# Down stage: a 64-row product made a 128-row one, and the work around it shared out anew

## The chip, the cores and the metric

The kernel runs on one core of one Trainium2 chip. The metric is the device time of one execution in microseconds (us). The engines are TensorE (PE in the profile; its weight loads are PEld), VectorE (DVE), ScalarE (ACT), GpSimd (POOL) and SyncE (SP), which here issues transfers.

## What is computed

A cross-attention block and then a quantised feed-forward block, over 32 batches of 128 tokens with 256 channels. Only the second block matters here:

```python
x = x + xattn(layernorm(x), ctx, ...)
def ffn(x, clip_x, clip_down, w_gate, w_up, w_down):      # hidden width 704
    xq = act_fake_quant(x, clip_x)            # round(x/scale), clip to -128..127, times scale
    h  = act_fake_quant(silu(xq @ q(w_gate).T) * (xq @ q(w_up).T), clip_down)
    return h @ q(w_down).T
x = x + ffn(layernorm(x), ...)
```

The scale of an activation comes from the largest absolute value of the whole tensor. So all of h must exist before any of it can be rounded, and the down product is a stage of its own at the end. Its contraction over 704 is five chunks of 128 rows and one of 64.

## The kernel before

All instruction streams are written out by hand, one per engine, and semaphores order them: an engine waits until a semaphore has a count. There is no planner. Three stages follow each other: attention with both layer norms (to some 258 us), gate and up products with the maximum of h (262 to 312 us), and the **down stage** (from 314.7 us), which the change is about.

The 32 batches are taken as 8 groups (NG) of 4 batches, GT = 512 tokens. h lies in SBUF with its hidden index on the partitions: `Hb[:, g, m, :]` for chunks m = 0 to 4, f32. Chunk 5 has only 64 rows (LASTM), so two groups share one tile `Hb5[:, g // 2, :]`: an even group has partitions 0 to 63, an odd one 64 to 127. `hidden(g, m)` names these.

In the down stage group g goes through these steps:

- **Rounding** to int16 with the scale `hs`: ScalarE writes `h16[g % 2]` (L925), five chunks of 128x512 a group; for an even g also `h165` (L928), which holds chunk 5 of two groups. Group 0 and part of group 1 are shared with VectorE (L919, L1438, L1456). ScalarE counts `act_h1`. It waits until VectorE has clipped group g - 2 (`dve_hq`).
- **Clipping** to bf16: VectorE, `clip_h` (L1426): chunk 5 of this group alone, on 64 partitions, into `hq5` (L1429), then the other five chunks in one instruction into `hq[g % 2]` (L1430), which counts `dve_hq`.
- **The down product**: TensorE, L717 to L734. A group has two halves of two token tiles. Per tile five products `hq x wdT` of 128 rows (L731) and one of 64 rows (L732), into half a PSUM bank. A finished half counts `pe_y`. A bank is written again when its scaling two groups before is done.
- **Scaling** out of PSUM: VectorE, `scale_y` (L1444), by the row `wdrow`, into `y[g % 2][half]` (L1449, 128x512 f32). It waits for the product and for the output transfer that last read this y.
- **The sum with X**: for half 0 on GpSimd (L1050), for half 1 on VectorE (L1472). Group 7 is all VectorE's (L1476, L1483).
- **The output**: SyncE sends each half, 256 KB, after its sum (L391).

VectorE's loop (L1458) sets the order of its part: round g clips group g + 1, scales both halves of group g, and adds X to half 1. So the clip that TensorE needs for group g + 1 stands behind the scalings and the sum of group g - 1. On GpSimd nothing but its sums runs in this stage.

Of the kernel before, what the change touches and what calls it, by code (L numbers as in the profile page):

```python
# [16 lines left out]
BF16 = mybir.dt.bfloat16  # L17
# [80 lines left out]
def xattn_ffn(nc, x, ctxT, Wq, Wk, Wv, Wo, vectors, w_gate, w_up, w_down, consts, out):  # L98
    with ExitStack() as stack:
        def sb(name, shape, dt=F32):  # L100
            return stack.enter_context(nc.sbuf_tensor(name, shape, dt))
# [28 lines left out]
        wgT = sb("wgT", [P, KC, M6 * P], BF16)  # L130
        wuT = sb("wuT", [P, KC, M6 * P], BF16)
        wdT = sb("wdT", [P, M6, C], BF16)
        wscale = sb("wscale", [P, 3, M6])
        winv = sb("winv", [P, 3, M6])
        small = sb("small", [P, 16])
# [94 lines left out]
        h16 = [sb(f"h16{k}", [P, 5, GT], I16) for k in range(2)]  # L230
        h165 = sb("h165", [P, GT], I16)
        hq = [sb(f"hq{k}", [P, 5, GT], BF16) for k in range(2)]
        hq5 = sb("hq5", [P, GT], BF16)
        y = [[sb(f"y{k}{h}", [P, 2, C]) for h in range(2)] for k in range(2)]


# [91 lines left out]
            eng.matmul(ps_o[:, 256:256 + P], ones[:, :], spread_diag[:, :], start=True, stop=True) \  # L328
               .then_inc(s["pe_small"], 1)

        NINIT = 9
        NCONST = 6

        @block.sync
        def _(eng):
            def load_x(b):

                wait(eng, s[f"x{b.par}_in"], (b - 2).pair_count(16, 16))
                eng.dma_start(b.of(X), b.rows(x).rearrange("o t c -> t o c")).then_inc(s[f"x{b.par}_in"], 16)

            def load_wo():

                rows = Wo.rearrange("(c k v e d) n -> c e v d k n", c=2, k=2, v=2, e=2)
                for c in range(2):
                    for e in range(2):
                        for v in range(2):
                            at = 64 * c + 32 * e + 16 * v
                            eng.dma_start(wo[at:at + 16, :, :], rows[c, e, v]).then_inc(s["wo_in"], 16)

            def load_ctx(b):  # L350

                wait(eng, s["pe_v"], (b - 2).count())
                src = b.rows(ctxT)
                eng.dma_start(ctx[b.par][:, 0:1, :], src[:, 0:P, :].rearrange("o c t -> c o t")) \
                   .then_inc(s[f"ctx{b.par}_in"], 16)
                eng.dma_start(ctx[b.par][0:CK2, 1:2, :], src[:, P:CK, :].rearrange("o c t -> c o t")) \
                   .then_inc(s[f"ctx{b.par}_in"], 16)

            def step(b):
                if b.i is None and b.c < 0:  # L360
                    return
                if (b + 6).there():
                    load_x(b + 6)
                if (b + 2).there():
                    load_ctx(b + 2)

                if b.i is None and b.c == 0:
                    gate_or_up_load(eng, w_up, wu_f, "wu_in")
                if b.i is None and b.c == 1:
                    load_wo()  # L370
                if b.i is None and b.c == 2:
                    down_load(eng)

            load_x(Ix(0))
            load_ctx(Ix(0))
            load_x(Ix(1))
            load_ctx(Ix(1))
            for b in (2, 3, 4):
                load_x(Ix(b))
            gate_or_up_load(eng, w_gate, wg_f, "wg_in")  # L380
            load_x(Ix(5))
            batch_steps(step)

            for g in range(NG):
                for half in range(2):
                    if (g, half) == (NG - 1, 1):
                        break
                    added = "dve_res" if half or g == NG - 1 else "pool_y"
                    eng.wait_ge(s[added], NG if g == NG - 1 else g + 1)
                    at = G * g + 2 * half  # L390
                    eng.dma_start(out[at:at + 2].rearrange("o t c -> t o c"),  # L391
                                  y[g % 2][half][:, :, :]).then_inc(s[f"out{g % 2}_done"], 16)


            for t in range(2):
                eng.wait_ge(s["dve_res"], NG + 1 + t)
                eng.dma_start(out[B - 2 + t], y[(NG - 1) % 2][1][:, t, :]).then_inc(s[f"out{(NG - 1) % 2}_done"], 16)

            for par in range(2):
                eng.wait_ge(s[f"out{par}_done"], 32 * (NG // 2) + 16 * par)  # L400

        @block.tensor
        def _(eng):
# [310 lines left out]
            spread_max(eng, 2)  # L714
            keep_busy_between(BANK_C, wgT, 6)

            for g in range(NG):  # L717
                rows = slice(LASTM * (g % 2), LASTM * (g % 2) + LASTM)
                for half in range(2):
                    eng.wait_ge(s["dve_hq"], half + 1 if g == 0 else g + 2)  # L720
                    wait(eng, s["dve_y"], 2 * (g - 2) + half + 1)
                    bank = ps_up[1 + half] if g % 2 else ps_gate[half]
                    for t in range(2):
                        tok = slice((2 * half + t) * P, (2 * half + t + 1) * P)
                        to = bank[:, t * C:(t + 1) * C]
                        if (g, half, t) == (NG - 1, 1, 1):

                            eng.wait_ge(s["dve_y"], 2 * NG - 3)
                            to = ps_gate[0][:, 0:C]
                        for m in range(5):  # L730
                            eng.matmul(to, hq[g % 2][:, m, tok], wdT[:, m, :], start=(m == 0), stop=False)  # L731
                        mm = eng.matmul(to, hq5[rows, tok], wdT[rows, 5, :], start=False, stop=True)  # L732
                        if t == 1 or (g, half) == (NG - 1, 1):
                            mm.then_inc(s["pe_y"], 1)  # L734

        @block.scalar
        def _(eng):
# [110 lines left out]
            def last_batches():  # L848
                b = Ix(LATE)
                copy_weights(0)  # L850
                copy_weights(1)
                negative(b, 0)
                negative(b, 1)
                exps(b, 0)

                eng.wait_ge(s["dve_neg"], 2)
                tiles = pT[b.par][:, 2:4, :]
                eng.activation(tiles, tiles, ACT.Exp).then_inc(s["act_exp"], 1)
                eng.activation(small[:, 8:9], round_sb[:, 0:1], ACT.Silu)
                for piece in range(2, 6):  # L860
                    copy_weights(piece)

            batch_steps(steps)
            last_batches()
# [56 lines left out]
            for g in range(1, NG):  # L921
                wait(eng, s["dve_hq"], g if g > 1 else 0)

                for m in range(3 if g == 1 else 5):
                    act = eng.activation(h16[g % 2][:, m, :], Hb[:, g, m, :], ACT.Copy, scale=hs[:, m:m + 1])  # L925
                if g % 2 == 0:
                    eng.wait_ge(s["dve_hq"], g + 1)
                    act = eng.activation(h165[:, :], hidden(g, 5), ACT.Copy, scale=hs[:, 5:6])  # L928
                act.then_inc(s["act_h1"], 1)

        @block.gpsimd
        def _(eng):
            fills = [(ones[:, :], 1.0), (vaug[0][:, :, :], 1.0), (eps_sb[:, :], EPS), (minus_half[:, :], -0.5),
                     (vaug[1][:, :, :], 1.0), (round_sb[:, 0:1], ROUND), (round_sb[:, 1:2], 0.0), (HMAX[:, :, :], 0.0),
                     (shifts[:, :], 0.0)]
            for dst, value in fills:
                eng.memset(dst, value).then_inc(s["pool_init"], 1)
# [107 lines left out]
                        clip_x(g + 2)  # L1045

            for g in range(NG - 1):
                eng.wait_ge(s["dve_y"], 2 * g + 1)
                yb = y[g % 2][0][:, :, :]
                eng.tensor_tensor(yb, yb, X[:, G * g:G * g + 2, :], ALU.add).then_inc(s["pool_y"], 1)  # L1050

        @block.vector
        def _(eng):
# [371 lines left out]

            def clip_h(g, tok):  # L1426

                rows = slice(LASTM * (g % 2), LASTM * (g % 2) + LASTM)
                eng.tensor_scalar(hq5[rows, tok], h165[rows, tok], QMAX, -QMAX - 1, ALU.min, ALU.max)  # L1429
                eng.tensor_scalar(hq[g % 2][:, :, tok], h16[g % 2][:, :, tok], QMAX, -QMAX - 1, ALU.min, ALU.max) \  # L1430
                   .then_inc(s["dve_hq"], 1)

# [25 lines left out]
            for g in range(NG):  # L1458
                if g + 1 < NG:
                    eng.wait_ge(s["act_h1"], g + 3)  # L1460
                    wait(eng, s["pe_y"], 2 * g)
                    if g == 0:
                        eng.wait_ge(s["dve_h16"], 8)
                    clip_h(g + 1, slice(0, GT))
                if g == 0:
                    small_step(eng.tensor_scalar(wdrow[:, :], ps_t[1][:, 0:C], small[:, 4:5], None, ALU.mult))
                scale_y(g, 0)
                if g < NG - 1:
                    scale_y(g, 1)
                    eng.wait_ge(s["dve_y"], 2 * g + 2)  # L1470
                    yb = y[g % 2][1][:, :, :]
                    eng.tensor_tensor(yb, yb, X[:, G * g + 2:G * g + 4, :], ALU.add).then_inc(s["dve_res"], 1)  # L1472

            eng.wait_ge(s["dve_y"], 2 * NG - 1)
            yb = y[(NG - 1) % 2][0][:, :, :]
# [50 lines left out]
```

## Time and profile before

| | us |
|---|---|
| Median of 3 runs (351.59 to 352.89) | 351.83 |
| The profiled execution | 351.5 |
| Its span, first to last instruction | 349.7 |
| Busy in the span: PE / DVE / ACT / POOL | 326.1 / 314.8 / 276.2 / 250.3 |
| Window 314 to 346, busy: PE / DVE / ACT / POOL | 30.10 / 29.49 / 24.56 / 8.90 |

Durations and sums are of the one profiled execution. "Span" is what the profile sees; some 1.8 us of the device time lie outside it. An idle engine costs something only if it is on the path that sets the end, which the chain of waits shows. In rows below, `[2.39 <-DVE y L1449]` is idle time of the engine before the instruction, and what ended it.

### The profile page before, as it was taken

To read this page: it belongs to the slowest core of one execution; us is meant where nothing else is said; L and a number is where in the kernel's file an instruction comes from. 1 tells how busy PE (TensorE), PEld (TensorE's weight loads), DVE (VectorE), ACT (ScalarE), POOL (GpSimd) and SP (SyncE) were. 2 spreads that over 40 slices of the span, in tenths; PEclk is the share of its full clock that TensorE was granted. 3 is DMA by queue.
4 is the path that set the end of the run, shared out by engine and by line. 5 is a ranking of instruction groups with operands and counts; after the bars stand their busy time and mean duration, and the time that the engine had idled before them with its cause. 6 is when DMAs were issued, how large, how long until landed. Compare 5 with 4: busy or idle time off the path is not lost.

```text
span 349.7 us, 10841 instructions
## 1 busy us (share of the span) xinstructions
PE 326.1 (93%) x3999; PEld 244.1 (70%) x3999; DVE 314.8 (90%) x623; ACT 276.2 (79%) x522; POOL 250.3 (72%) x423
## 2 busy tenths in 40 slices
PE   8789999999999899999999999999969999987995
PEld 5667887877888678888888888886734444443553
DVE  3689999999999999999899999999985999988897
ACT  3388878798888898888888888887828999839980
POOL 4855688998889799898989899966535777541341
PEclk9999999999999999999999999999989999998999
DMA  6545101110101101001111000000000000000535
GB/s 181 153 130 146 31 26 42 41 31 26 30 29 38 43 29 31 29 28 38 47 28 29 28 24 15 14 13 2 2 0 2 1 3 0 0 3 0 176 126 180
DMA packets 19760, 15.71 MB, mean 45 GB/s; under 512 B 2426, under 2 KB 19452, under 8 KB 19708
## 3 DMA queue, kind: packets, MB, share of 16 engines
q1 hardware_dynamic: 18704, 14.16, 13.5%
q10 hardware_dynamic: 1004, 0.86, 0.8%
q8 instruction: 32, 0.52, 0.6%
q14 instruction: 20, 0.16, 0.2%
HBM read 10.82 MB, written 4.19 MB: 43 GB/s over the span
## 4 chain that ended last, share of the span: by engine, by line
PE 57%; DVE 23%; issue 10%; ACT 7%; DMA 1%; DVEq 0%; POOL 0%; ACTq 0%; POOLq 0%
PE ps_g L535 6%; PE ps_s L506 6%; PE ps_g L555 6%; PE ps_g L455 6%; DVE mx L1061 5%; PE ps_s L488 4%; PE ps_g L439 4%; PE ps_g L441 3%; PE ps_g L466 3%; PE ps_g L467 3%; PE ps_g L407 3%; PE ps_g L670 2%; PE ps_g L731 2%; DVE qa L1086 2%; ACT Hb L885 2%
## 5 line engine op out<-in xcount | busy, mean ns | idle before, releaser
L754 ACT ACTIVATE pT<-ps_g 128x512 f32<-128x512 f32 x126 | 65.1, 604 | 22.8 <-PE ps_g L535 22.7
L1061 DVE TENSOR_REDUCE mx<-ps_s 128x16 f32<-128x2048 f32 x32 | 73.3, 2289 | 4.1 <-PE ps_s L506 3.5
L760 ACT ACTIVATE pT<-pT 128x1024 f32<-128x1024 f32 x63 | 67.4, 1070 | 0.0
L952 POOL TENSOR_SCALAR pT<-pT 128x1024 f32<-128x1024 f32 x31 | 32.3, 1041 | 18.0 <-ACT pT L760 16.6
L535 PE MATMUL ps_g<-qa,ka 32*128 32x128 f32 x1024 | 37.6, 282 | 3.1 <-issue 2.3
L535 PEld LDWEIGHTS ps_g<-qa,ka 32*128 32x128 f32 x1024 | 32.2, 186 | 9.0 <-issue 8.9
L506 PE MATMUL ps_s<-km,qT 32*128 32x256 f32 x512 | 34.6, 379 | 3.3 <-ACT xhT L795 2.5
L455 PE MATMUL ps_g<-xhT,wq 128*128 128x128 f32 x256 | 33.9, 275 | 0.6 <-ACT xhT L795 0.6
L555 PE MATMUL ps_g<-pT,vaug 128*32 128x128 f32 x992 | 33.5, 276 | 0.0
L944 POOL TENSOR_TENSOR ka<-km,spare_row 128x512 f32<-128x512 f32 x32 | 33.5, 1046 | 0.0
L488 PE MATMUL ps_s<-wo,attnT 128*128 128x256 f32 x124 | 32.0, 381 | 0.8 <-DVE attnT L1158 0.8
L1043 POOL TENSOR_TENSOR Hb<-Hb,upc 128x512 f32<-128x512 f32 x20 | 25.3, 1272 | 10.1 <-ACT upc L892 10.1
L555 PEld LDWEIGHTS ps_g<-pT,vaug 128*32 128x32 f32 x992 | 25.2, 109 | 10.1 <-ACT pT L754 9.9
L455 PEld LDWEIGHTS ps_g<-xhT,wq 128*128 128x128 f32 x256 | 31.1, 191 | 0.8 <-issue 0.8
L982 POOL TENSOR_TENSOR attn<-o,rc 128x256 f32<-128x256 f32 x31 | 19.6, 632 | 16.4 <-DVE rc L1151 16.4
L789 ACT ACTIVATE km<-ps_g,evenodd 128x256 f32<-128x256 f32 x64 | 26.9, 472 | 4.1 <-PE ps_g L441 4.1
L1086 DVE SCALAR_TENSOR_TENSOR qa<-qT,own_rows,ps_s 128x256 f32<-128x256 f32 x64 | 26.0, 447 | 4.3 <-PE ps_s L517 4.2
L439 PE MATMUL ps_g<-ctx,wk 128*128 128x128 f32 x128 | 28.4, 304 | 0.3 <-ACT pT L754 0.3
L992 POOL TENSOR_TENSOR rstd<-vareps,minus_half 128x1 f32<-128x1 f32 x30 | 28.0, 932 | 0.0
L506 PEld LDWEIGHTS ps_s<-km,qT 32*128 32x128 f32 x512 | 24.6, 186 | 4.4 <-issue 3.3
L885 ACT ACTIVATE Hb<-ps_g,gate_scale 128x512 f32<-128x512 f32 x40 | 27.0, 703 | 0.9 <-PE ps_g L670 0.7
L1367 DVE TENSOR_REDUCE HMAX<-Hb 128x1 f32<-128x512 f32 (+2 forms) x24 | 26.2, 1123 | 0.7
(179 smaller groups left out, 808.1 us busy)
## 6 DMA issues: line engine op xcount, KB each, us to landing
X<-in_x SPq DMA_DIRECT2D x32, 128.0 KB, 2.3
out<-y SPq DMA_DIRECT2D x15, 256.0 KB, 2.4
ctx<-in_ctxT SPq DMA_DIRECT2D x32, 64.0 KB, 1.8
ctx<-in_ctxT SPq DMA_DIRECT2D x32, 32.0 KB, 2.0
wd_f<-in_w_down SPq DMA_DIRECT2D x1, 704.0 KB, 4.3
wg_f<-in_w_gate SPq DMA_DIRECT2D x1, 640.0 KB, 4.3
wu_f<-in_w_up SPq DMA_DIRECT2D x1, 640.0 KB, 4.5
wq<-in_Wq ACTq DMA_DIRECT2D x1, 256.0 KB, 4.3
```

What stands on the lines that cost most here:

```text
L439: eng.matmul(BANK_B[:, c * P:(c + 1) * P], wk[:, 0, c * P:(c + 1) * P], ctx[n.par][:, 0, :], start=True, stop=False)
L455: mm = eng.matmul(BANK_C[:, c * P:(c + 1) * P], wq[:, k, c * P:(c + 1) * P], xhT[:, k, :], start=(k == 0), stop=(k == KC - 1))
L488: mm = eng.matmul(bank[:, 0:C], attnT[:, k, :], wo[:, k, :], start=(k == 0), stop=(k == KC - 1))
L506: mm = eng.matmul(ps_s[:, w, 2 * c * P:2 * (c + 1) * P], qT[b.par][rows, c, :], km[b.par][rows, c, :, :].rearrange("p e t -> p (e t)"), st ...
L535: mm = eng.matmul(bank[:, j * P:(j + 1) * P], ka[b.par][rows, c, e, :], qa[rows, c, e, :], start=True, stop=True)
L555: mm = eng.matmul(strips[32 * j:32 * j + 32, w // 2, w % 2], vaug[m.par][:, head(w, j), :], pT[m.par][:, w, j * P:(j + 1) * P].rearrange(" ...
L754: eng.activation(pT[b.par][:, w, :], STRIPS[w], ACT.Relu, scale=-1.0).then_inc(s["act_neg"], 1)
L760: eng.activation(tiles, tiles, ACT.Exp, scale=-1.0).then_inc(s["act_exp"], 1)
L885: eng.activation(hidden(g, m), ps_gate[i % 2][:, :], ACT.Silu, scale=gate_scale[:, m:m + 1]) \
L944: eng.tensor_tensor(ka[n.par][:, :, :, :], km[n.par][:, :, :, :], row, ALU.add).then_inc(s["pool_ka"], 1)
L1061: eng.tensor_reduce(mx[:, :, :], ps_s[:, :, :].rearrange("p w (j t) -> p w j t", j=4), AX.X, ALU.max).then_inc(s["dve_max"], 1)
L1086: rows = eng.scalar_tensor_tensor(out=qa[:, :, e, :], in0=qT[b.par][:, :, :], scalar=own_rows[:, e:e + 1], in1=shift, op0=ALU.mult, op1=AL ...
```

## The change

The last product of a tile now takes all 128 partitions. `hq5` holds chunk 5 of both groups of a pair, and there are two of it, one for each parity of pairs; it is clipped once a pair. The other operand is a new tile `wd5` with two versions of the last 64 rows of the weights: in one the lower half holds them and the upper is zero, in the other the reverse. GpSimd fills it with zeros at the start, and ScalarE copies the two halves in once `wdT` is there, at the end of the attention stage. GpSimd makes the sums with X of both halves of groups 0 to 6. ScalarE rounds four chunks instead of five for groups 2 to 7. VectorE rounds chunk 4 of group g + 2 at the end of round g, and waits for that (`dve_h16`) before it clips. The semaphore counts on SyncE follow.

```diff
@@ -130,6 +130,9 @@
         wgT = sb("wgT", [P, KC, M6 * P], BF16)
         wuT = sb("wuT", [P, KC, M6 * P], BF16)
         wdT = sb("wdT", [P, M6, C], BF16)
+
+
+        wd5 = sb("wd5", [P, 2, C], BF16)
         wscale = sb("wscale", [P, 3, M6])
         winv = sb("winv", [P, 3, M6])
         small = sb("small", [P, 16])
@@ -230,7 +233,7 @@
         h16 = [sb(f"h16{k}", [P, 5, GT], I16) for k in range(2)]
         h165 = sb("h165", [P, GT], I16)
         hq = [sb(f"hq{k}", [P, 5, GT], BF16) for k in range(2)]
-        hq5 = sb("hq5", [P, GT], BF16)
+        hq5 = [sb(f"hq5{k}", [P, GT], BF16) for k in range(2)]
         y = [[sb(f"y{k}{h}", [P, 2, C]) for h in range(2)] for k in range(2)]
 
 
@@ -328,7 +331,7 @@
             eng.matmul(ps_o[:, 256:256 + P], ones[:, :], spread_diag[:, :], start=True, stop=True) \
                .then_inc(s["pe_small"], 1)
 
-        NINIT = 9
+        NINIT = 10
         NCONST = 6
 
         @block.sync
@@ -385,15 +388,17 @@
                 for half in range(2):
                     if (g, half) == (NG - 1, 1):
                         break
-                    added = "dve_res" if half or g == NG - 1 else "pool_y"
-                    eng.wait_ge(s[added], NG if g == NG - 1 else g + 1)
+                    if g == NG - 1:
+                        eng.wait_ge(s["dve_res"], 1)
+                    else:
+                        eng.wait_ge(s["pool_y"], 2 * g + half + 1)
                     at = G * g + 2 * half
                     eng.dma_start(out[at:at + 2].rearrange("o t c -> t o c"),
                                   y[g % 2][half][:, :, :]).then_inc(s[f"out{g % 2}_done"], 16)
 
 
             for t in range(2):
-                eng.wait_ge(s["dve_res"], NG + 1 + t)
+                eng.wait_ge(s["dve_res"], 2 + t)
                 eng.dma_start(out[B - 2 + t], y[(NG - 1) % 2][1][:, t, :]).then_inc(s[f"out{(NG - 1) % 2}_done"], 16)
 
             for par in range(2):
@@ -714,8 +719,8 @@
             spread_max(eng, 2)
             keep_busy_between(BANK_C, wgT, 6)
 
+            eng.wait_ge(s["act_misc"], 2)
             for g in range(NG):
-                rows = slice(LASTM * (g % 2), LASTM * (g % 2) + LASTM)
                 for half in range(2):
                     eng.wait_ge(s["dve_hq"], half + 1 if g == 0 else g + 2)
                     wait(eng, s["dve_y"], 2 * (g - 2) + half + 1)
@@ -729,7 +734,7 @@
                             to = ps_gate[0][:, 0:C]
                         for m in range(5):
                             eng.matmul(to, hq[g % 2][:, m, tok], wdT[:, m, :], start=(m == 0), stop=False)
-                        mm = eng.matmul(to, hq5[rows, tok], wdT[rows, 5, :], start=False, stop=True)
+                        mm = eng.matmul(to, hq5[g // 2 % 2][:, tok], wd5[:, g % 2, :], start=False, stop=True)
                         if t == 1 or (g, half) == (NG - 1, 1):
                             mm.then_inc(s["pe_y"], 1)
 
@@ -859,6 +864,10 @@
                 eng.activation(small[:, 8:9], round_sb[:, 0:1], ACT.Silu)
                 for piece in range(2, 6):
                     copy_weights(piece)
+                eng.wait_ge(s["act_wT"], 6)
+                eng.wait_ge(s["pool_init"], NINIT)
+                eng.copy(wd5[0:LASTM, 0, :], wdT[0:LASTM, 5, :])
+                eng.copy(wd5[LASTM:, 1, :], wdT[LASTM:, 5, :]).then_inc(s["act_misc"], 1)
 
             batch_steps(steps)
             last_batches()
@@ -921,7 +930,7 @@
             for g in range(1, NG):
                 wait(eng, s["dve_hq"], g if g > 1 else 0)
 
-                for m in range(3 if g == 1 else 5):
+                for m in range(3 if g == 1 else 4):
                     act = eng.activation(h16[g % 2][:, m, :], Hb[:, g, m, :], ACT.Copy, scale=hs[:, m:m + 1])
                 if g % 2 == 0:
                     eng.wait_ge(s["dve_hq"], g + 1)
@@ -931,7 +940,7 @@
         @block.gpsimd
         def _(eng):
             fills = [(ones[:, :], 1.0), (vaug[0][:, :, :], 1.0), (eps_sb[:, :], EPS), (minus_half[:, :], -0.5),
-                     (vaug[1][:, :, :], 1.0), (round_sb[:, 0:1], ROUND), (round_sb[:, 1:2], 0.0), (HMAX[:, :, :], 0.0),
+                     (vaug[1][:, :, :], 1.0), (round_sb[:, 0:1], ROUND), (round_sb[:, 1:2], 0.0), (HMAX[:, :, :], 0.0), (wd5[:, :, :], 0.0),
                      (shifts[:, :], 0.0)]
             for dst, value in fills:
                 eng.memset(dst, value).then_inc(s["pool_init"], 1)
@@ -1045,9 +1054,10 @@
                         clip_x(g + 2)
 
             for g in range(NG - 1):
-                eng.wait_ge(s["dve_y"], 2 * g + 1)
-                yb = y[g % 2][0][:, :, :]
-                eng.tensor_tensor(yb, yb, X[:, G * g:G * g + 2, :], ALU.add).then_inc(s["pool_y"], 1)
+                for half in range(2):
+                    eng.wait_ge(s["dve_y"], 2 * g + half + 1)
+                    yb, at = y[g % 2][half][:, :, :], G * g + 2 * half
+                    eng.tensor_tensor(yb, yb, X[:, at:at + 2, :], ALU.add).then_inc(s["pool_y"], 1)
 
         @block.vector
         def _(eng):
@@ -1425,8 +1435,8 @@
 
             def clip_h(g, tok):
 
-                rows = slice(LASTM * (g % 2), LASTM * (g % 2) + LASTM)
-                eng.tensor_scalar(hq5[rows, tok], h165[rows, tok], QMAX, -QMAX - 1, ALU.min, ALU.max)
+                if g % 2 == 0:
+                    eng.tensor_scalar(hq5[g // 2 % 2][:, tok], h165[:, tok], QMAX, -QMAX - 1, ALU.min, ALU.max)
                 eng.tensor_scalar(hq[g % 2][:, :, tok], h16[g % 2][:, :, tok], QMAX, -QMAX - 1, ALU.min, ALU.max) \
                    .then_inc(s["dve_hq"], 1)
 
@@ -1459,17 +1469,17 @@
                 if g + 1 < NG:
                     eng.wait_ge(s["act_h1"], g + 3)
                     wait(eng, s["pe_y"], 2 * g)
-                    if g == 0:
-                        eng.wait_ge(s["dve_h16"], 8)
+                    eng.wait_ge(s["dve_h16"], 8 + g)
                     clip_h(g + 1, slice(0, GT))
                 if g == 0:
                     small_step(eng.tensor_scalar(wdrow[:, :], ps_t[1][:, 0:C], small[:, 4:5], None, ALU.mult))
                 scale_y(g, 0)
                 if g < NG - 1:
                     scale_y(g, 1)
-                    eng.wait_ge(s["dve_y"], 2 * g + 2)
-                    yb = y[g % 2][1][:, :, :]
-                    eng.tensor_tensor(yb, yb, X[:, G * g + 2:G * g + 4, :], ALU.add).then_inc(s["dve_res"], 1)
+                if g + 2 < NG:
+
+                    eng.tensor_scalar(h16[g % 2][:, 4, :], hidden(g + 2, 4), hs[:, 4:5], None, ALU.mult) \
+                       .then_inc(s["dve_h16"], 1)
 
             eng.wait_ge(s["dve_y"], 2 * NG - 1)
             yb = y[(NG - 1) % 2][0][:, :, :]
```
## Rows read from the trace of the kernel before

**Rows 1.** The page, part 4: shares of the span in the chain of waits.
```profile
PE 57%; DVE 23%; issue 10%; ACT 7%; DMA 1%; DVEq 0%; POOL 0%; ACTq 0%; POOLq 0%
```
**Rows 2.** Timeline of TensorE, down stage: start us, length us, engine, line, operation, count.
```profile
318.83 1.25 PE L731 MATMUL ps_g<-wdT,hq 128*128 128x256 bf16 x5
...
325.15 0.72 PE L731 MATMUL ps_g<-wdT,hq 128*128 128x256 bf16 x5
325.80 0.28 PE L732 MATMUL ps_g<-wdT,hq 64*128 64x256 bf16 x1
326.01 0.72 PE L731 MATMUL ps_g<-wdT,hq 128*128 128x256 bf16 x5
```
**Rows 3.** Timeline of VectorE: a late round of its loop, then the end.
```profile
340.97 0.29 DVE L1429 TENSOR_SCALAR hq<-h 64x512 bf16<-64x512 int16 x1
341.27 0.83 DVE L1430 TENSOR_SCALAR hq<-h 128x2560 bf16<-128x2560 int16 x1
342.01 1.28 DVE L1449 TENSOR_TENSOR y<-ps_g,wdrow 128x512 f32<-128x512 f32 x2
343.33 1.27 DVE L1472 TENSOR_TENSOR y<-y,X 128x512 f32<-128x512 f32 x1
...
345.23 0.69 DVE L1476 TENSOR_TENSOR y<-y,X 128x512 f32<-128x512 f32 x1
...
347.08 0.42 DVE L1483 TENSOR_TENSOR y<-y,X 128x256 f32<-128x256 f32 x1
```
**Rows 4.** Timeline of GpSimd, down stage: the first and the last of seven sums.
```profile
321.49 1.27 POOL L1050 TENSOR_TENSOR y<-y,X 128x512 f32<-128x512 f32 x1 [10.89 <-DVE y L1449]
...
342.78 1.27 POOL L1050 TENSOR_TENSOR y<-y,X 128x512 f32<-128x512 f32 x1 [2.39 <-DVE y L1449]
```
**Rows 5.** Timeline of VectorE: the start of its loop.
```profile
319.16 0.29 DVE L1429 TENSOR_SCALAR hq<-h 64x512 bf16<-64x512 int16 x1
...
320.72 0.69 DVE L1449 TENSOR_TENSOR y<-ps_g,wdrow 128x512 f32<-128x512 f32 x1
```
**Rows 6.** Groups by line, 314 to 350 us: count, merged busy us, mean ns, idle before.
```profile
L925 ACT ACTIVATE h<-Hb,hs 128x512 int16<-128x512 f32 x33 | 20.6, 706 | 0.0
L731 PE MATMUL ps_s<-wdT,hq 128*128 128x256 bf16 x75 | 10.8, 275 | 0.0
L1472 DVE TENSOR_TENSOR y<-y,X 128x512 f32<-128x512 f32 x7 | 7.0, 1004 | 0.2
L1449 DVE TENSOR_TENSOR y<-ps_g,wdrow 128x512 f32<-128x512 f32 x8 | 5.4, 687 | 0.6 <-PE ps_g L732 0.6
L1456 DVE TENSOR_SCALAR h<-Hb,hs 128x512 int16<-128x512 f32 x2 | 0.9, 472 | 0.0
```
**Rows 7.** Timelines of VectorE and GpSimd in the attention stage, around two casts.
```profile
85.90 0.55 DVE L1226 CAST wg_q<-wg_i 128x1536 bf16<-128x1536 int16 x1
...
85.28 0.72 POOL L1010 TENSOR_TENSOR X<-X,vectors_sb 128x256 f32<-128x256 f32 x1
...
131.17 0.67 DVE L1226 CAST wu_q<-wu_i 128x1536 bf16<-128x1536 int16 x1
...
130.88 0.55 POOL L1003 TENSOR_SCALAR Z<-X,less,rstd 128x256 f32<-128x256 f32 x1
131.39 1.03 POOL L1010 TENSOR_TENSOR X<-X,vectors_sb 128x256 f32<-128x256 f32 x1
```
**Rows 8.** Timelines of GpSimd and ScalarE where the fill and the copies go.
```profile
4.10 0.19 POOL L963 TENSOR_TENSOR vareps<-mv,eps_sb 128x1 f32<-128x1 f32 x1 [1.78 <-DVE mv L1174]
...
261.05 0.72 ACT L870 ACTIVATE xs<-Z,small 128x512 int16<-128x512 f32 x1 [5.84 <-DVE small L1330]
```
**Rows 9.** The page, part 6: output transfers: count, KB each, us to landing.
```profile
out<-y SPq DMA_DIRECT2D x15, 256.0 KB, 2.4
```
**Rows 10.** Windows: us, busy of PE, PEld, DVE, ACT, POOL (count), clock, DMA.
```profile
314.00:318.00 4.00, 2.14 (x15) 1.05 (x13) 3.33 (x13) 3.33 (x8) 0.00 (x0) 0.99 0.00 0
318.00:320.00 2.00, 2.00 (x10) 0.79 (x7) 1.88 (x5) 2.00 (x4) 0.00 (x0) 0.50 0.00 0
```

## The prediction

> **What bounds the kernel now.** I read the chain of waits first, because the engines' busy shares are averages over two different stages. Over the whole span it is mostly TensorE, then VectorE [rows 1]. All that the diff touches on the path lies in the last stage, from 314.7 us on, so I read that stage's timeline engine by engine. Three engines run there almost without a gap:
> - TensorE: a tile of tokens is five 128-row products and one 64-row product. The five start at 325.15, the sixth at 325.80, the next tile at 326.01: 0.86 us a tile, 3.46 us a group of four tiles [rows 2]. Five full products take 0.65 us from first start to the start of what follows, where each step inside is 0.11 ((0.72 - 0.27)/4, with 0.27 for the last one's own duration [rows 6]). Six at that step make 0.65. So each switch to 64 rows and back costs 0.21 us a tile beyond a full product, 6.8 us over 32 tiles.
> - VectorE: the end of one round of its loop is in rows 3: clip of chunk 5 (0.29), clip of the other five (0.83), two scalings from PSUM, one sum with X. Each starts where the one before ends. I use t0 for the end of the first scaling of a round (GpSimd starts its sum 0.08 us behind it: 321.41 and 321.49 [rows 4, 5]). t0 of round 0 is 321.41 and of round 6 it is 342.78 - 0.08 = 342.70. Six rounds take 21.29 us, 3.55 each.
> - ScalarE: 33 roundings with 20.6 us of merged busy time, 0.62 us each, 5 or 6 in a group: 3.4 us a group [rows 6].
> So the stage is balanced: TensorE sets the end in its first half, VectorE (3.55 a group) in the second. A change must lower all three.
>
> **What the change does to each, by durations alone.** TensorE goes to 4 x 0.65 = 2.6 us a group. ScalarE loses chunk 4 from group 2 on: 4 or 5 roundings, 2.8 us a group. VectorE loses the sum (7 of 1.004 [rows 6]), loses the clip of chunk 5 in every second group, and gets the rounding of chunk 4 (0.47 alone, 0.9 for two merged, so some 0.4 behind another operation [rows 6]): 0.74 (clip, 341.27 to 342.01) + 1.4 (two scalings) + 0.4 = 2.6, and 0.2 to 0.3 more with chunk 5 [rows 3]. GpSimd goes from one sum of 1.27 us a group to two, 2.54 [rows 4].
>
> **The cost that those sums hide: one port for VectorE and GpSimd.** VectorE's sum with X takes 0.69 us when GpSimd is quiet (345.23) and 1.27 when it starts at 343.33 inside GpSimd's sum of 342.78 to 344.05: it ends 0.55 us behind that [rows 3, 4]. The scalings, one input in PSUM, are not stretched (0.69 throughout). The clip and the rounding never meet GpSimd in this stage now, so I take them from elsewhere. A cast from int16 to bf16 takes 0.55 alone and 0.67 when it starts at 131.17 inside a GpSimd operation of 130.88 to 131.43: it ends 0.41 behind it. And the GpSimd sum queued next, 0.72 alone, takes 1.03 and ends 0.58 behind the cast's end [rows 7]. So they exclude each other for a whole operation, who waits first goes first, and what remains after the wait is the duration less some 0.14.
> The Trainium skill (SBUF — State Buffer, section "Who interferes with whom") calls the pair an exclusive lock, held for the full instruction by whoever issues first, and counts tensor_scalar in the two-port modes among its takers. That it holds for exactly this clip and rounding no row here shows; the sum for a lock is the forecast below, without it the fourth rival.
>
> **The new round, from t0.** GpSimd's first sum: 0.08 to 1.35. Second scaling: to 0.70. Rounding of chunk 4 asks at 0.72, waits to 1.35, ends 1.35 + 0.29 = 1.64 (0.47 less its lead; 512 elements at the rate of the rows, between 0.26 and 0.33). GpSimd's second sum has been ready since 0.78 and is queued at the port; the clip may only start when the rounding is complete (it waits on dve_h16). So the second sum runs to 1.64 + 1.27 - 0.15 = 2.76. Clip: ends 2.76 + 0.69 = 3.45, or with chunk 5 ahead 2.76 + 0.14 + 0.74 = 3.64. Next t0 0.60 behind it (342.10 to 342.70 [rows 3, 4]). Rounds of 4.05 and 4.24 us, three of each from round 0 to 6: 24.87, against 21.29. For this price the bounds are 2.9 us a round (no lock; the fourth rival) and 4.7 (nothing overlaps: 2 x 1.27 + 0.47 + 0.83 + half of 0.29 + 0.69 for a scaling, which over six rounds would add 3.3 us, 358); I take 4.14, since both sides of the lock are measured.
>
> **The sum.** Start: clip of group 1 loses chunk 5, which takes 0.29 at 319.16; the first scaling stands behind it on the same engine (320.72, 0.69 [rows 5]), so t0 of round 0 comes 0.32 earlier, 321.09. t0 of round 6: 345.96, +3.26. End: GpSimd's two sums now lie at t0 + 0.08 to 2.60, so VectorE's last sum (L1476) waits for them and ends at 3.15; now it ends at 345.92 - 342.70 = 3.22 [rows 3]. From there the path is as it was, to 347.50 and the last transfer: -0.07. TensorE's last group starts 0.55 before t0 and needs 2.75: at 2.2, early enough. Total +3.2 us. The profiled execution, 351.5 (span 349.7), becomes 354.7; it lies 0.33 under the median of 351.83, so I predict 355.0.
>
> **What I cost at nothing.** The fill of wd5 on GpSimd stands where GpSimd then waits 1.78 us for VectorE [rows 8]; bare, below the 1.27 of a sum of that width. The two copies into wd5 on ScalarE lie ahead of a wait of 5.84 us; bare, each below the 0.71 of a rounding twice as wide [rows 6, 8]. TensorE's wait on act_misc is over 50 us later. ScalarE's roundings: 2.8 a group under 4.14. The output transfers are one semaphore count apart in the same order on SyncE's queue; each needs 2.4 us to land [rows 9], so y returns at t0 + 2.76 + 2.5 = 5.3, and is wanted at 8.29 - 0.69 = 7.6. h16 chunk 4 of a parity is free since its clip lies a round back.
>
> **Rivals.**
> 1. Low clock on top. With rounds of 4.14 TensorE is busy 2.65, 64%. It was busy 2.14 of 4.0 us at 314 to 318, and from 318 to 320 its clock was 0.50, 1.2 GHz; with waits of 1.5 us in each group that could come back [rows 10]. There five products take 1.25 instead of 0.72 [rows 2]: 6 x 0.21 x 4 = 5.0 us a group, 0.9 over the round, and 2.5 more if it meets the last group: 356 to 357.5. The Trainium skill (TensorE: Matmul & The Clock Gate, section "HAM oscillation — how this bites in real kernels") describes bursts between waits that each start cold. Against it: the gaps are short. 12%.
> 2. The clip slips in right behind the rounding, ahead of GpSimd's waiting sum. Then the port is never idle, but holds 2 x 1.26 + 0.29 + 0.69 + 0.1 = 3.6 a round, as long as now. t0 of round 6 at 342.6, the end as now: 351.7, no change. Against it: the semaphore between the two. 15%.
> 3. The forecast: both GpSimd sums are waited out, 355.0. 48%; its own range 353.3 to 356.5.
> 4. The other side: clip and rounding do not take the port, or GpSimd gets out of their way. Then a round is 2.7 on VectorE, 2.8 on ScalarE, and y decides: ready at t0 + 2.6, landed at 5.1, scaled again by 5.8, 2.9 a round. 6 x 2.9 brings t0 of round 6 to 338.5, and the end, with no sum to wait out, gains 0.9: 349.7 - 4.2 - 0.9 = 344.6, so 346.7. It decides as soon as a round is under 3.55. For it: three engines are relieved at once. 25%, with mixtures down to 349.
>
> **Numbers.** A measurement tells about 0.5% from no change here, 1.8 us. Faster: rival 4 and a little of 2, 0.27; same 0.13; slower 0.60 (forecast and rival 1). The range runs from 347.5, which leaves most of rival 4 out (17%), to 358, the bound of the price.
>
> **What would show it.** Right: GpSimd's sums in pairs, the second stretched to about 1.4; clips of 1.2 to 2 us that end 0.7 behind a GpSimd sum; rounds of 4.1; TensorE waiting 1.5 us a group for the clip (L1430 before), with its tile at 0.65; the chain through VectorE and GpSimd. Wrong: clips still at 0.83 beside a running GpSimd sum, or GpSimd's second sum behind the clip.

## The result, and the profile after

The changed kernel is slower: 354.69 us (median of 16 runs) against 351.44 (16 runs of the kernel before beside them), ratio 1.0098, 95% interval 1.008 to 1.0116. That is +3.4 us by the ratio and +3.25 by the medians, where +3.2 was forecast. The ratio leaves out one run of the kernel before that fell into a slower state (357.86 us).

The profiled execution took 353.26 us, its span 351.5. In it the down stage begins earlier, at 312.96 (start of the instruction that makes `hs`), where the kernel before had 314.41. Over all profiles of this study that start lies between 312.7 and 314.9, in no order that follows the edits, so I compare the stage alone, from the start of `hs` to the end of the span: 35.29 us before, 38.54 after, +3.25.

The page, part 4: shares of the span in the chain of waits (before in [rows 1]). VectorE's share grew from 23% to 27%, TensorE's fell from 57% to 53%.

```profile
PE 53%; DVE 27%; issue 11%; ACT 7%; POOL 1%; DVEq 1%; ACTq 0%; POOLq 0%
```

Timeline of the kernel after, VectorE, one round with the clip of a pair's chunk 5 and one without (start us, length us, engine, line, operation, count; before in [rows 3]):

```profile
338.04 1.14 DVE L1439 TENSOR_SCALAR hq<-h 128x512 bf16<-128x512 int16 x1
339.10 0.81 DVE L1440 TENSOR_SCALAR hq<-h 128x2560 bf16<-128x2560 int16 x1
339.84 1.28 DVE L1459 TENSOR_TENSOR y<-ps_s,wdrow 128x512 f32<-128x512 f32 x2
341.04 1.11 DVE L1481 TENSOR_SCALAR h<-Hb,hs 128x512 int16<-128x512 f32 x1
342.28 1.67 DVE L1440 TENSOR_SCALAR hq<-h 128x2560 bf16<-128x2560 int16 x1
343.87 1.27 DVE L1459 TENSOR_TENSOR y<-ps_g,wdrow 128x512 f32<-128x512 f32 x2
```

and GpSimd beside it (before in [rows 4]):

```profile
340.59 1.27 POOL L1060 TENSOR_TENSOR y<-y,X 128x512 f32<-128x512 f32 x1 [1.57 <-DVE y L1459]
341.82 1.44 POOL L1060 TENSOR_TENSOR y<-y,X 128x512 f32<-128x512 f32 x1
```

Read them together. GpSimd's first sum ends at 341.86; VectorE's rounding, issued at 341.04, ends at 342.15, 0.29 behind it. GpSimd's second sum ends at 343.26, 1.11 behind the rounding. The clip ends at 343.95, 0.69 behind the second sum. Each waits for the one before; 0.29, 1.12 and 0.69 were the forecast's figures, and the trace shows 0.29, 1.11 and 0.69.

Groups by line, 314 to 352 us (before in [rows 6]; the rounding's 1066 ns against 472 alone, the clip's 1182 against 0.83 us in [rows 3]):

```profile
L1060 POOL TENSOR_TENSOR y<-y,X 128x512 f32<-128x512 f32 x14 | 18.6, 1350 | 19.4 <-DVE y L1459 19.4
L1440 DVE TENSOR_SCALAR hq<-h 128x2560 bf16<-128x2560 int16 x7 | 8.3, 1182 | 0.5
L1481 DVE TENSOR_SCALAR h<-Hb,hs 128x512 int16<-128x512 f32 x6 | 6.4, 1066 | 0.0
L1439 DVE TENSOR_SCALAR hq<-h 128x512 bf16<-128x512 int16 x3 | 3.4, 1143 | 0.4
```

TensorE's timeline (before in [rows 2]): a tile takes 0.66 us (341.29 to 341.95) instead of 0.86, and from group 2 on each group waits for its clip.

```profile
341.29 0.71 PE L736 MATMUL ps_g<-wdT,hq 128*128 128x256 bf16 x5
341.84 0.27 PE L737 MATMUL ps_g<-wd,hq 128*128 128x256 bf16 x1
341.95 0.71 PE L736 MATMUL ps_g<-wdT,hq 128*128 128x256 bf16 x5
...
344.00 0.72 PE L736 MATMUL ps_s<-wdT,hq 128*128 128x256 bf16 x5 [1.24 <-DVE hq L1440]
```

Windows (us, busy of PE, PEld, DVE, ACT, POOL, then clock and DMA; before in [rows 10]): TensorE is busy 2.54 of 4.0 us, with a wait of 1.46 for a clip in this stretch, and its clock stays at 1.00, 2.4 GHz.

```profile
338.00:342.00 4.00, 2.54 (x24) 2.03 (x23) 3.96 (x5) 0.87 (x2) 2.43 (x3) 1.00 0.37 131
```

### The profile page after: what moved, and what is told of

The parts are those of the page before. It is cut to its first block, busy times and chain, and to the rows that moved or that the text cites. A ratio compares the mean times of both kernels' runs of the same rounds, so it can differ in the third digit from the quotient of the medians.

```text
span 351.5 us, 10835 instructions
## 1 busy us (share of the span) xinstructions
PE 318.1 (90%) x3992; PEld 245.0 (70%) x3999; DVE 319.1 (91%) x618; ACT 273.8 (78%) x518; POOL 260.9 (74%) x431
## 4 chain that ended last, share of the span: by engine, by line
PE 53%; DVE 27%; issue 11%; ACT 7%; POOL 1%; DVEq 1%; ACTq 0%; POOLq 0%
PE ps_g L540 6%; PE ps_s L511 6%; PE ps_g L560 6%; PE ps_g L460 6%; DVE mx L1071 5%; PE ps_s L493 4%; PE ps_g L444 4%; PE ps_g L446 3%; PE ps_g L471 3%; PE ps_g L472 3%; PE ps_g L675 2%; DVE y L1459 2%; DVE qa L1096 2%; PE ps_g L412 2%; DVE HMAX L1377 2%
## 5 line engine op out<-in xcount | busy, mean ns | idle before, releaser
L1060 POOL TENSOR_TENSOR y<-y,X 128x512 f32<-128x512 f32 x14 | 18.6, 1350 | 19.4 <-DVE y L1459 19.4
```

## The experiments

Three parts can be set one by one: **A** the 128-row product with `wd5` and the paired clip; **B** both sums with X on GpSimd; **C** chunk 4 rounded by VectorE. The change is A, B and C. Ratios are to the kernel before, run beside each; "stage" is as above, from the profiled execution, against 35.29; "round" is the mean distance of the first scalings of rounds 0 to 6. Of each edit only the main lines are shown, some of them shortened.

| kernel | ratio, 95% interval | stage us | round us |
|---|---|---|---|
| before | 1 | 35.29 | 3.55 |
| the change (A, B, C) | 1.0098 (1.0080 to 1.0116) | 38.54 | 4.15 |
| e1_ab: A, B | 1.0015 (0.9995 to 1.0035) | 35.59 | 3.49 |
| e2_a: A | 0.9942 (0.9921 to 0.9963) | 33.79 | 3.34 |
| e3_ac: A, C | 1.0069 (1.0045 to 1.0094) | 37.50 | 3.96 |
| e4_bc: B, C | 1.0107 (1.0083 to 1.0131) | 40.24 | 4.39 |
| e5_order: A, B, C, rounding moved | 1.0109 (1.0070 to 1.0148) | 38.74 | 3.94 (4.20 without the last) |
| e6_nosum: GpSimd's sums cut short | 0.9836 (0.9793 to 0.9878) | 29.83 | 2.80 |
| e7_best: A and three edits | 0.9955 (0.9934 to 0.9976) | 33.64 | 3.24 |
| e8_delay: A and two edits | 0.9972 (0.9953 to 0.9991) | 33.75 | 3.27 |

**e6_nosum** takes the suspected cause away.

```diff
-    eng.tensor_tensor(yb, yb, X[:, at:at + 2, :], ALU.add)
+    eng.tensor_tensor(yb[:, 0, 0:1], yb[:, 0, 0:1], X[:, at, 0:1], ALU.add)
```

> The changed kernel with GpSimd's fourteen sums with X cut to one column each (the rest of X is left out there). If the port is the whole cause: clips at 0.83 and roundings at 0.47, rounds of 2.8 to 2.9 with ScalarE as the bound, VectorE's last sum at 0.69 instead of 1.42: 346 us, ratio 0.983 to 0.986. Rival (VectorE's instructions are long by themselves, in the new shapes): rounds stay near 4.1, ratio 1.005 to 1.01.

Measured 345.47 us. Groups by line of this kernel: the same clip and the same rounding, same shapes, at 825 and 478 ns.

```profile
L1440 DVE TENSOR_SCALAR hq<-h 128x2560 bf16<-128x2560 int16 x7 | 5.8, 825 | 0.6
L1481 DVE TENSOR_SCALAR h<-Hb,hs 128x512 int16<-128x512 f32 x6 | 2.9, 478 | 0.0
L1486 DVE TENSOR_TENSOR y<-y,X 128x512 f32<-128x512 f32 x1 | 0.7, 692 | 0.0
```

So the stretching of VectorE is GpSimd's doing: without its sums a round takes 2.80. The waits of VectorE that are left behind the start of the stage are for TensorE, 0.7 us in all, and none for ScalarE, which the expectation named as the bound. The run does more than set the port free, though: each y is also ready for its transfer 1.1 to 1.6 us earlier, as a sum of one column takes 0.19 or 0.36 instead of 1.27 or 1.44. So 345.47 us is a bound from below for a change in which the two engines did not meet.

**e5_order** asks who goes first when VectorE has two such operations directly behind each other: the rounding stands behind the clip.

```diff
                     clip_h(g + 1, slice(0, GT))
+                if g + 2 < NG:
+                    eng.tensor_scalar(h16[g % 2][:, 4, :], hidden(g + 2, 4), ...)
```

> The changed kernel with VectorE's rounding of chunk 4 directly behind its clip instead of behind the second scaling; the same instructions. It tells who goes first at the port when VectorE's next operation follows with no wait for a semaphore. If GpSimd's waiting sum gets in between clip and rounding: clip asks at 0.72, ends 2.04, the second sum runs to 3.16, rounding to 3.45, next t0 at 4.05 or 4.24: no change against the changed kernel, 354.7, ratio to before 1.008 to 1.012. If VectorE keeps the port over both: clip and rounding end at 2.4, the second sum slides beside the next scalings, rounds of 3.5 to 3.6: 351, ratio 0.998 to 1.001.

No gain, as the first case said: ratio 1.0109 from four runs (the last round has no rounding and is short, but VectorE then waits 2.1 us for TensorE). Timelines of VectorE, GpSimd and TensorE:

```profile
333.15 1.52 DVE L1440 TENSOR_SCALAR hq<-h 128x2560 bf16<-128x2560 int16 x1
334.59 1.49 DVE L1475 TENSOR_SCALAR h<-Hb,hs 128x512 int16<-128x512 f32 x1
...
332.71 3.08 POOL L1060 TENSOR_TENSOR y<-y,X 128x512 f32<-128x512 f32 x2 [1.76 <-DVE y L1459]
...
340.03 1.25 PE L736 MATMUL ps_g<-wdT,hq 128*128 128x256 bf16 x5 [2.52 <-DVE hq L1440]
```

The clip ends at 334.67, GpSimd's second sum at 335.79, 1.12 behind it, and the rounding at 336.08, 0.29 behind that. GpSimd, whose second sum had waited since its first one ended at 333.98, got in between two operations that VectorE issued back to back.

The last line is the first rival of the prediction, in this kernel: behind a wait of 2.52 us TensorE ran at 1.2 GHz (granted clock 0.50 from 340 to 342 us), and its next group took 4.23 us instead of 2.62. The last group could otherwise have started at 343.05, when its clip was done, and not at 344.26. So some 1.2 us of this run's time, an estimate from these rows, is the clock's. The ratio alone would not settle the question; the rounds before, of 4.20 us, do.

**e1_ab, e2_a, e3_ac, e4_bc** undo the parts.

```diff
# without C (e1_ab, e2_a)
-                for m in range(3 if g == 1 else 4):
+                for m in range(3 if g == 1 else 5):
# without B (e2_a, e3_ac): GpSimd for half 0 only, and behind VectorE's scale_y(g, 1)
+                    eng.tensor_tensor(yb, yb, X[:, G * g + 2:G * g + 4, :], ALU.add)
# without A (e4_bc)
-    mm = eng.matmul(to, hq5[g // 2 % 2][:, tok], wd5[:, g % 2, :], ...)
+    mm = eng.matmul(to, hq5[rows, tok], wdT[rows, 5, :], ...)
```

With the first edit VectorE's rounding and its wait go too; with the second SyncE's counts follow; with the third chunk 5 is clipped in every round again, on 64 partitions.

> The changed kernel with chunk 4 rounded by ScalarE again, as before the change (five chunks a group from group 2 on); 128-row product and both GpSimd sums stay. Port theory (VectorE's clips and roundings and GpSimd's sums exclude each other, who waits first goes first): with no rounding between the two sums, the clip waits out only the rest of the first sum, and the second sum follows it. From the end t0 of the first scaling: clip asks at 0.72, in a steady state runs from 1.79 to 2.48, next t0 at 3.08, or 3.27 with chunk 5. ScalarE then needs 3.4 a group and becomes the bound. Rounds of 3.3 to 3.4 instead of 4.14: 350 us, ratio to the kernel before 0.995 to 0.997. Rival (VectorE slows because two GpSimd sums a round block it twice whatever it does): rounds of 4.1, 354 to 355. Rival (the 128-row product is what costs): 354 to 355.

> Only the 128-row product with the paired clip of chunk 5; sums and rounding shared out as before the change. TensorE needs 2.6 a group, VectorE loses a clip of 0.2 to 0.3 in every second round, ScalarE stays at 3.4. Theory: VectorE and ScalarE bound at 3.4 a round, against 3.55: 350.3 us, ratio 0.996 to 0.998. Rival (TensorE was the true bound of the stage before): its 0.86 a group is gained whole, 6 us, ratio 0.983. Rival (the zero rows or the copies cost): ratio above 1.002.

> The changed kernel with the sum of half 1 back on VectorE, GpSimd with one sum a group; 128-row product and chunk 4 on VectorE stay. Port theory: from t0 the sum asks at 0.72, waits for GpSimd to 1.35, ends 1.90; rounding 2.3, clip 3.05, next t0 3.65, or 3.85 with chunk 5, GpSimd idle meanwhile, so clips at 0.83 and roundings at 0.47 in the trace. Rounds of 3.75, 352.2 us, ratio 1.001 to 1.004. Rival (GpSimd's second sum costs nothing, the rounding on VectorE is the whole loss): as slow as the changed kernel, ratio 1.010.

> The changed kernel with the 64-row product and the clip of chunk 5 in every round, as before the change; both GpSimd sums and chunk 4 on VectorE stay. Theory (TensorE's gain is hidden under rounds of 4.14): TensorE's 3.46 a group still fits, only VectorE's clip of chunk 5 comes back, 0.2 to 0.3 in three rounds and at the start: 355.5 to 356, ratio 1.012 to 1.015. Rival (TensorE's gain is paid out in part): up to 6 us slower than the changed kernel, ratio 1.02 or more.

e2_a came out better than expected, 2.0 us ahead of the kernel before by its ratio. Its timeline shows VectorE without a gap, its sum stretched to 1.27 by GpSimd in every round:

```profile
334.60 0.28 DVE L1437 TENSOR_SCALAR hq<-h 128x512 bf16<-128x512 int16 x1
334.80 0.81 DVE L1438 TENSOR_SCALAR hq<-h 128x2560 bf16<-128x2560 int16 x1
335.54 1.27 DVE L1457 TENSOR_TENSOR y<-ps_s,wdrow 128x512 f32<-128x512 f32 x2
336.84 1.27 DVE L1480 TENSOR_TENSOR y<-y,X 128x512 f32<-128x512 f32 x1
338.04 0.81 DVE L1438 TENSOR_SCALAR hq<-h 128x2560 bf16<-128x2560 int16 x1
```

By the timelines its gain is not TensorE's saving at all. TensorE now waits 6.0 us for clips in this stage (1.9 before), and the rounds say where the gain lies: the first scalings stood 3.45, 3.65, 3.44, 3.67, 3.44 and 3.64 us apart, and now stand 3.45, 3.24, 3.43, 3.24, 3.44 and 3.24 apart. Only the rounds that clipped an odd group's chunk 5 became shorter. Here is one of them in the kernel before, timelines of VectorE and GpSimd:

```profile
325.25 0.69 DVE L1449 TENSOR_TENSOR y<-ps_s,wdrow 128x512 f32<-128x512 f32 x1 [0.41 <-PE ps_s L732]
325.98 0.77 DVE L1472 TENSOR_TENSOR y<-y,X 128x512 f32<-128x512 f32 x1
326.77 0.29 DVE L1429 TENSOR_SCALAR hq<-h 64x512 bf16<-64x512 int16 x1
327.08 0.83 DVE L1430 TENSOR_SCALAR hq<-h 128x2560 bf16<-128x2560 int16 x1
...
324.92 1.27 POOL L1050 TENSOR_TENSOR y<-y,X 128x512 f32<-128x512 f32 x1 [2.16 <-DVE y L1449]
```

The second scaling waits 0.41 us for TensorE, but VectorE's sum behind it ends 0.56 behind GpSimd's (326.75 against 326.19), and 0.55 or 0.56 behind it in each of the seven rounds, whether the scaling waited or not. So these waits, 1.2 us in four rounds, lay under the wait for the port, and TensorE's shorter tiles gained nothing in the rounds. An odd group's clip of chunk 5 cost 0.41: the next clip starts 0.31 behind its start, and it starts itself 0.02 behind the end of the sum, where a clip in e2_a starts 0.08 ahead of that end. Three of them explain the 1.25 us by which the six rounds shrank; with 0.28 by the one ahead of round 0 that makes the 1.5 us of the stage. TensorE's shorter tiles would count once the waits for the port are gone: in e6_nosum a round takes 2.80, and a group took TensorE 3.46 before. No run sets the 128-row product and the paired clip apart; this account rests on the timelines.

e3_ac missed its range by the rounding. I had priced it at 0.4; it is 0.61 on the path (339.29 to 339.90), 0.47 of its own and 0.14 until the clip behind it, which waits for its end, has started. (In e5_order, where the operation behind it does not wait for its end, that one starts 0.40 behind it: 323.21 to 323.61.) Clip and rounding are unstretched there, as expected, since GpSimd is idle beside them.

```profile
338.10 1.27 DVE L1479 TENSOR_TENSOR y<-y,X 128x512 f32<-128x512 f32 x1
339.29 0.47 DVE L1482 TENSOR_SCALAR h<-Hb,hs 128x512 int16<-128x512 f32 x1
339.90 0.29 DVE L1437 TENSOR_SCALAR hq<-h 128x512 bf16<-128x512 int16 x1
```

e1_ab missed too: 351.68 us where I expected 350. I had let VectorE keep the port over both clips. Timelines of VectorE and GpSimd:

```profile
336.02 0.77 DVE L1439 TENSOR_SCALAR hq<-h 128x512 bf16<-128x512 int16 x1 [0.55 <-ACT h L937]
336.71 1.89 DVE L1440 TENSOR_SCALAR hq<-h 128x2560 bf16<-128x2560 int16 x1
...
335.37 1.27 POOL L1060 TENSOR_TENSOR y<-y,X 128x512 f32<-128x512 f32 x1
336.59 1.32 POOL L1060 TENSOR_TENSOR y<-y,X 128x512 f32<-128x512 f32 x1
...
344.62 0.69 DVE L1459 TENSOR_TENSOR y<-ps_s,wdrow 128x512 f32<-128x512 f32 x1 [2.19 <-DMA out<-y]
```

The clip of chunk 5 ends at 336.79, GpSimd's second sum at 337.91 (1.12 behind), the clip at 338.60 (0.69 behind). The later sums then delay the return of y: 2.19 us in the last round (last line). Against e2_a the six rounds cost 0.9 us more and the end, from the first scaling of round 6, another 0.9. The rival, that two GpSimd sums block VectorE twice whatever it does, was right in half of the rounds.

e4_bc: the return to the 64-row product costs nothing that the ratios can tell (1.0107 against 1.0098), so with B and C in place TensorE's saving is hidden, as forecast; the loss of 0.8 us or more against the change that I expected is within the intervals, but not shown by them. In its profiled execution the stage is 1.70 us longer than with A: 0.28 by the clip ahead of round 0, 0.47 in the first round, where a scaling waits 1.02 us for TensorE behind its stretch at the low clock, and 0.31 to 0.36 in each of the three rounds that clip an odd group's chunk 5; the other two are as long as with A.

By the ratios, in us of 351.4: from A (-2.0), B adds 2.6, C adds 4.5, both together 5.5. On top of each other C costs 2.9 and B 1.0. B's 1.0 is within the intervals of the two ratios; the stages of the profiled executions differ by 1.04. The rounding on VectorE is the larger half of the loss, and with GpSimd back at one sum (e3_ac) it costs this by its own length on VectorE, unstretched: six times 0.61 is 3.7, and the stage is 3.71 longer than e2_a's.

**e7_best and e8_delay** try to use the port's times: GpSimd's one sum waits for VectorE's clip, so that it lies beside the scalings, and y has three buffers; e7_best also gives chunk 4 of even groups to VectorE.

```diff
+                    if g + 2 < NG:
+                        eng.wait_ge(s["dve_hq"], g + 4)
                     eng.tensor_tensor(yb, yb, X[:, at:at + 2, :], ALU.add)
```

> The 128-row product alone (as in e2_a), with three things more: GpSimd's one sum a group starts only when VectorE has clipped group g + 2, so that it lies beside the two scalings, which read PSUM and do not need the port; y has three buffers; ScalarE gives chunk 4 of the even groups from 2 on to VectorE. Port theory: VectorE's sum falls from 1.27 to 0.69, the round on VectorE is 0.74 + 1.3 + 0.6, with 0.2 for chunk 5 or 0.5 for the rounding in turn: 2.85 to 3.15; ScalarE 3.1 a group. Rounds of 3.1 against 3.34 in e2_a: 347.5 us, ratio 0.989. Rival (the sum's 1.27 is no wait for GpSimd but its own length beside the scalings): rounds of 3.6 to 3.7, ratio above 0.998.

> As e7_best, but ScalarE keeps all its roundings. Port theory: VectorE's sum at 0.69 and VectorE no longer the bound (2.64 to 2.85 a round), but ScalarE's 5.5 roundings of 0.62 make 3.4 a group: rounds as in e2_a, ratio 0.993 to 0.996, VectorE now waiting for ScalarE before a clip. Rival (ScalarE is not a bound): rounds under 3.0, ratio below 0.988.

Timelines of VectorE and GpSimd in e7_best:

```profile
339.84 1.28 DVE L1459 TENSOR_TENSOR y<-ps_g,wdrow 128x512 f32<-128x512 f32 x2
341.15 0.73 DVE L1482 TENSOR_TENSOR y<-y,X 128x512 f32<-128x512 f32 x1
341.81 0.68 DVE L1459 TENSOR_TENSOR y<-ps_s,wdrow 128x512 f32<-128x512 f32 x1
342.52 1.04 DVE L1490 TENSOR_TENSOR y<-y,X 128x512 f32<-128x512 f32 x1
...
340.07 2.95 POOL L1060 TENSOR_TENSOR y<-y,X 128x512 f32<-128x512 f32 x2 [1.43 <-DVE hq L1440]
```

The sum fell from 1.27 to 0.73, so the port theory holds. The time did not follow: both ratios lie above what I expected, 0.989 and 0.993 to 0.996. Rounds shortened only by 0.1 (e7_best, where the rounding's 0.61 took most of it back) and 0.07 (e8_delay, where VectorE now waits for ScalarE ahead of two clips, 0.88 and 0.74 us, as the expectation said: ScalarE's rounding of chunk 5 ends at 328.60 and 335.34, the clips start at 328.63 and 335.38. The profile puts the first wait down to TensorE, whose group that this clip waits for had been done since 325.75). And the end grew: from the last pair of scalings to the end of the span 8.2 and 8.1 us against 7.7 in e2_a, since GpSimd does its last two sums late, in one stretch of 2.95, and VectorE's last sum waits for that (1.04). The three stages are within 0.15 us, the intervals of e2_a and e7_best overlap widely. All three beat both kernels; e2_a, the smallest edit, is as fast as any.

## Why the prediction came out

| step | forecast | measured |
|---|---|---|
| start: t0 of round 0 after `hs` begins | 0.32 earlier | 0.28 earlier (6.72 against 7.00) |
| six rounds | 24.87 us (4.05 and 4.24) | 24.87 (4.04 and 4.25) |
| end, from t0 of round 6 | 0.07 less | 0.05 less (6.95 against 7.00) |
| the stage | +3.2 | +3.25; +3.4 by the ratio |
| GpSimd's second sum | about 1.4 | 1.44 |
| TensorE's tile, and its wait a group | 0.65, 1.5 | 0.66, 1.2 to 1.5 (0.9 ahead of group 2) |

What carried it is that both sides of the port were priced from one event in another stage ([rows 7]) and the order of the waits followed. That six rounds agree to the hundredth is partly luck: the single rounds are up to 0.02 off, to either side. By durations alone the change looked like a gain of 0.6 us or more a round; that is the fourth rival, and e6_nosum shows about what it would have been worth: 345.5 us, where the rival said 346.7. It took 2.9 a round, with y as the bound; e6_nosum has 2.80 and no wait for y, but as its sums are short and y comes back earlier, it does not test that bound.

Where single steps failed:
- "TensorE sets the end in its first half" was wrong, and with it "A change must lower all three": e2_a leaves ScalarE its roundings and is faster. The rounds of the kernel before were 3.45 and 3.65 us from the first one on, set by GpSimd's sum, VectorE's sum behind it and the clips. With TensorE 0.86 us a group faster (e2_a) the rounds without an odd group's chunk 5 stayed at 3.43 to 3.45. The forecast of +3.2 did not hang on it, as TensorE waits for clips in every group of the changed kernel from group 2 on.
- Against the second rival I put the semaphore between rounding and clip. The semaphore is not what decides: e5_order and e1_ab show GpSimd going in between two operations with no semaphore between them. The rival falls all the same, and for a stronger reason.
- ScalarE was to fit under the rounds unseen. It does, but waits 4.4 us for VectorE, mostly at the rounding of chunk 5 of an even group, which may start only when the clip of the group before is done. This costs nothing at 4.14 a round.
- The rounding at 0.4 us was too low (0.61 with the wait behind it, e3_ac). In the change itself this was hidden: the 0.14 lies under GpSimd's second sum.
- The first rival, the low clock, did not come: the granted clock is 1.00 (2.4 GHz) from 320 us on, with TensorE busy 64 to 69% of the time from 324 us on. That is one execution, of the faster ones: over the 16 runs the mean granted clock lies between 0.984 and 0.993, lower in the slower ones, and no trace shows where they lost it. In e5_order the low clock did come, behind a wait of 2.52 us. The Trainium skill's "HAM oscillation — how this bites in real kernels" (TensorE: Matmul & The Clock Gate) describes bursts that start cold; with waits of 1.2 to 1.5 us the trace of the changed kernel shows none. The rival's sum does not come out either: 0.9 and 2.5 on top of 355.0 make 358.4, not 357.5, and a low clock in all six rounds would add 0.9 six times.
- The forecast did not say which edit costs how much, and the runs correct the picture: it spoke of the two sums throughout, yet C costs more than B in either order once A is in.

The Trainium skill's exclusive lock (SBUF — State Buffer, "Who interferes with whom") holds here for clip, rounding and VectorE's sum alike, whoever comes second: 0.81 against 1.67, 0.47 against 1.11, 0.69 against 1.27.

## What to carry to other kernels

Sum the instructions of two engines that share a port as one queue: VectorE's busy share, or GpSimd's idle one (8.9 of 32 us here), says nothing about room for more. Before moving work to relieve an engine, see that what it goes to is not on the same path: part A was worth 2 us by itself, by the timelines all of it from clips that VectorE was spared and none from TensorE, and the two moves made alongside it took 5.5. A wait that the profile shows on an engine costs nothing if another wait behind it ends at the same time with or without it. A work item that needs no port (here the scalings out of PSUM) is the place to put the other engine's operation beside, as long as the last one is not made late.

## What the runs showed of the hardware

- The port goes to the engine that has waited longer, after each single instruction: GpSimd's waiting sum went in between VectorE's two clips (336.79, 337.91, 338.60 in e1_ab), though VectorE issued both back to back.
- What is left of an operation after such a wait is the same each time in these timelines: 0.55 for a sum of 512 columns on VectorE, 0.29 for its rounding, 0.69 for the clip of 2560, 1.12 for GpSimd's sum, each 0.13 to 0.19 less than alone.
- Six products of 128 rows took 0.66 us a tile, where five of 128 and one of 64 took 0.86: filling the half-empty product with zeros made it cheaper by 0.2 us. On the path of the kernel before, by the timelines of e2_a, that saving was worth nothing.
- TensorE's granted clock stayed at 1.00 in the changed kernel's rounds, with waits of up to 1.5 us in each group. In e5_order two groups came behind waits of 2.52 us: the first ran at 1.00 (five products in 0.72 us), the second began at 0.50 (five in 1.25 us).
